# Moving the Q/K projections, rotary products and GpSimd's sums to earlier units of the pipeline, with products summed in place

### What is the reference?

```python
h = onehot(x) @ weight                                   # x: (8, 512) ids, weight: (8000, 256)
Q, K, V = split(layernorm(h) @ W_qkv.T)                  # 16 heads of 16
Q, K = rope(Q), rope(K)                                  # x0*cos - x1*sin, x0*sin + x1*cos
a = softmax(causal(Q @ K.T / sqrt(16))) @ V
h = h + a @ W_o.T
e = argmax(layernorm(h) @ gate_w.T)                      # one expert of 8 for each token
h = h + layernorm(h) + layernorm(h) @ expert_w[e].T
```

### What was edited?

- The four projections move from units 0-1, 2 and 4, 8-9, 11-12 to units 0-1, 2-3, 4-5, 7-8. The turn of the maxima of group 1 moves from unit 5 to 6, and the turn of the previous sequence's last attention group, with its division, from 7 to 10.
- The rotary products of the keys move from units 9 and 12 to 6 and 9. GpSimd's sums move from 6, 7, 13, 14 to 5, 6, 10, 11, its subtractions from 9, 15, 17, 21 to 8, 12, 16, 19. ScalarE's copies move from 9, 12, 16, 20 to 7, 11, 14, 18.
- Queries and keys no longer share one set of product buffers: the products with x0 go straight into `qk`, those with x1 into `turn[:, t]`, and the sum is done in place in `qk`. The wait of the key products for the sums of the queries goes.
- The first parts of the keys are stacked ahead of the last part of the queries and ahead of the maxima of group 2.

```diff
-        turn = sb("turn", [P, 4, S])
+        turn = sb("turn", [P, 2, 2, S])
...
+                    stack(sp, f, 0, 1)
                 max_rows(s, 2)
                 if last:
                     pads(E // 2, E + 1)
                 if not last:
-                    stack(sp, f, 0, 1)
...
             def rope_sum(f, t, eo):
                 pool.wait_ge(turned.sem, turned.at(f, 4 * t + eo + 3))
-                if t == 0:
-                    if low.due(f, 0):
-                        pool.wait_ge(low.sem, low.at(f, 0))
-                nc.gpsimd.tensor_tensor(qk[:, t, eo, :], turn[:, 2 * eo, :], turn[:, 2 * eo + 1, :],
+                nc.gpsimd.tensor_tensor(qk[:, t, eo, :], qk[:, t, eo, :], turn[:, t, eo, :],
                                         ALU.add if eo else ALU.subtract).then_inc(roped.sem, 1)
...
-                        if t in (6, 7):
-                            rope_sum(f, 0, t - 6)
-                        if t == 9:
+                        if t in (5, 6):
+                            rope_sum(f, 0, t - 5)
+                        if t == 8:
                             rest(f, 0)
-                        if t in (13, 14):
-                            rope_sum(f, 1, t - 13)
-                        if t == 15:
+                        if t in (10, 11):
+                            rope_sum(f, 1, t - 10)
+                        if t == 12:
                             low_part(f, 0)
-                        if t == 17:
+                        if t == 16:
                             rest(f, 1)
-                        if t == 21:
+                        if t == 19:
                             low_part(f, 1)
...
-                    if k == 5 and g < G - 1:
-                        max_row(s, g + 1, misc((2, 8, 13)[g]))
+                    if t in (6, 16, 27):
+                        max_row(s, g + 1, misc((3, 8, 13)[g]))
                     if not last:
-                        if t == 9:
+                        if t == 7:
                             high_part(f, 0)
-                        if t == 12:
+                        if t == 11:
                             middle_part(f, 0)
-                        if t == 16:
+                        if t == 14:
                             high_part(f, 1)
-                        if t == 20:
+                        if t == 18:
                             middle_part(f, 1)
...
-            def products(f, t, x_):
+            def products(f, t, x_, bank):
 
                 dve.wait_ge(qk_ps.sem, qk_ps.at(f, 2 * t + x_ + 1))
-                if roped.due(f, 2 * t):
-                    dve.wait_ge(roped.sem, roped.at(f, 2 * t))
+                if low.due(f, 0):
+                    dve.wait_ge(low.sem, low.at(f, 0))
                 for eo in range(2):
-                    nc.vector.tensor_tensor(turn[:, 2 * eo + x_, :], ps[:, misc(4 * t + x_), :],
+                    nc.vector.tensor_tensor((turn if x_ else qk)[:, t, eo, :], ps[:, bank, :],
                                             trig[:, (eo + x_) % 2, :], ALU.mult).then_inc(turned.sem, 1)
...
                         if t in (1, 4):
-                            products(f, 0, t // 4)
-                        if t in (9, 12):
-                            products(f, 1, t // 12)
-                        for piece in {16: (0,), 17: (1,), 18: (2, 3), 20: (4, 5), 22: (6, 7), 23: (8,),
+                            products(f, 0, t // 4, misc(t // 4))
+                        if t in (6, 9):
+                            products(f, 1, t // 9, misc((2, 4)[t // 9]))
...
-                        if t == 7:
-                            divide(b, G - 1, misc(3))
+                        if t == 10:
+                            divide(b, G - 1, misc(5))
...
-                        project_qk(f, 0, 0)
+                        project_qk(f, 0, 0, misc(0))
                     if t == 1 and not last:
                         pe.wait_ge(xt_rdy.sem, xt_rdy.at(f, 2))
-                        project_qk(f, 0, 1)
-                    if t in (2, 4) and not last:
-                        project_qk(f, 1, t // 4)
-                    if t == 5:
-                        if not last:
-                            pe.wait_ge(turned.sem, turned.at(f, 2))
-                        else:
-                            pe.wait_ge(r_step.sem, r_step.at(b, 0))
-                        turn_max(s, 1, misc(2))
-                    if t == 7 and not first:
+                        project_qk(f, 0, 1, misc(0))
+                    if t in (2, 3) and not last:
+                        project_qk(f, 1, t - 2, misc(1))
+                    if t in (4, 5) and not last:
+                        pe.wait_ge(turned.sem, turned.at(f, 2))
+                        project_qk(f, 2, t - 4, misc(2))
+                    if t == 6:
                         if not last:
                             pe.wait_ge(turned.sem, turned.at(f, 4))
                         else:
                             pe.wait_ge(at_rdy.sem, at_rdy.at(b, 3))
-                        turn_out(b, G - 1, misc(3))
-                    if t in (8, 9) and not last:
+                        turn_max(s, 1, misc(3))
+                    if t in (7, 8) and not last:
+                        pe.wait_ge(turned.sem, turned.at(f, 6))
+                        project_qk(f, 3, t - 7, misc(4))
+                    if t == 10 and not first:
                         pe.wait_ge(mt_rdy.sem, mt_rdy.at(s, 2))
-                        project_qk(f, 2, t - 8)
-                    if t in (11, 12) and not last:
-                        if first:
-                            pe.wait_ge(turned.sem, turned.at(f, 4))
+                        turn_out(b, G - 1, misc(5))
+                    if t == 13 and not first:
+                        if not last:
+                            pe.wait_ge(turned.sem, turned.at(f, 8))
                         else:
-                            pe.wait_ge(at_rdy.sem, at_rdy.at(b, G))
-                        project_qk(f, 3, t - 11)
-                    if t == 13 and not first:
+                            pe.wait_ge(r_step.sem, r_step.at(b, 0))
                         pe.wait_ge(at_rdy.sem, at_rdy.at(b, G))
-                        if not last:
-                            pe.wait_ge(turned.sem, turned.at(f, 6))
-                        else:
-                            pe.wait_ge(mt_rdy.sem, mt_rdy.at(s, 2))
                         turn_rows(attn, misc(6), 0, aT_ps)
                     if t == 15 and not first:
-                        if not last:
-                            pe.wait_ge(turned.sem, turned.at(f, 8))
                         turn_rows(attn, misc(7), 1, aT_ps)
                     if t == 16:
                         if first:
-                            pe.wait_ge(turned.sem, turned.at(f, 6))
+                            pe.wait_ge(turned.sem, turned.at(f, 8))
                         else:
                             pe.wait_ge(aT_rdy.sem, aT_rdy.at(b, 1))
                         turn_max(s, 2, misc(8))
                     if t == 18:
                         if first:
-                            pe.wait_ge(turned.sem, turned.at(f, 8))
+                            pe.wait_ge(mt_rdy.sem, mt_rdy.at(s, 2))
                         else:
                             pe.wait_ge(aT_rdy.sem, aT_rdy.at(b, 2))
                         turn_out(s, 0, misc(9))
```

More of the change, by code:

```diff
@@ L179, in tower @@
         tiles = sb("tiles", [1, 2, NT], I32)
-        tw = turn[0:1, :, 0:NT * E]
+        tw = turn[0:1, :, :, :].rearrange("p t e s -> p (t e) s")[:, :, 0:NT * E]
         tn = qk[0:1, 0, :, :].rearrange("p a s -> p (a s)")[:, 0:8 * NT].rearrange("p (a n) -> p a n", n=NT)
@@ L831, in start @@
                 for t in range(2):
-                    products(f, t, 0)
-                    products(f, t, 1)
+                    products(f, t, 0, MB)
+                    products(f, t, 1, MB + 1)
                     for eo in range(2):
                         dve.wait_ge(turned.sem, turned.at(f, 4 * t + eo + 3))
-                        nc.vector.tensor_tensor(qk[:, t, eo, :], turn[:, 2 * eo, :], turn[:, 2 * eo + 1, :],
+                        nc.vector.tensor_tensor(qk[:, t, eo, :], qk[:, t, eo, :], turn[:, t, eo, :],
                                                 ALU.add if eo else ALU.subtract).then_inc(roped.sem, 1)
@@ L862, in body @@
                         if t in (1, 4):
-                            products(f, 0, t // 4)
-                        if t in (9, 12):
-                            products(f, 1, t // 12)
-                        for piece in {16: (0,), 17: (1,), 18: (2, 3), 20: (4, 5), 22: (6, 7), 23: (8,),
+                            products(f, 0, t // 4, misc(t // 4))
+                        if t in (6, 9):
+                            products(f, 1, t // 9, misc((2, 4)[t // 9]))
+                        for piece in {16: (0,), 17: (1,), 18: (2, 3), 21: (4, 5), 22: (6, 7), 23: (8,),
```

(16 more changed lines are left out.)

### What does the profiler show before the change?

The page is one execution under the profiler, slowest core; times in us unless marked ns, Lnnn a source line. Parts: engine busy times, 40 slices in busy tenths (PEclk is TensorE's granted clock), DMA queues, the critical chain, the costliest instruction groups (busy, mean ns, idle before and its releaser), DMA issues.

```text
span 669.5 us, 12265 instructions
## 1 busy us (share of the span) xinstructions
PE 554.8 (83%) x3872; PEld 312.8 (47%) x3873; DVE 457.6 (68%) x1172; ACT 298.3 (45%) x553; POOL 328.0 (49%) x534
## 2 busy tenths in 40 slices
PE   0716987798899899988998999899989998777883
PEld 0313434444554455445544554455445554564562
DVE  3466784778777798787777977797768775454221
ACT  0120563455354555554545555554646566221220
POOL 4100781476238634862386348633662533337553
PEclk9976987798889799988897999798979999798997
DMA  4051340004101320141014201410230161277870
GB/s 121 8 162 39 130 154 32 2 19 127 56 13 61 120 73 33 56 134 44 18 57 130 61 33 58 130 48 36 80 117 27 66 127 20 85 232 222 242 226 25
DMA packets 45211, 57.32 MB, mean 86 GB/s; under 512 B 5713, under 2 KB 35952, under 8 KB 45016
## 3 DMA queue, kind: packets, MB, share of 16 engines
q1 hardware_dynamic: 37502, 40.94, 21.3%
q0 software_dynamic: 6016, 14.05, 5.7%
q10 hardware_dynamic: 1632, 1.57, 0.8%
HBM read 18.76 MB, written 16.07 MB: 52 GB/s over the span
## 4 chain that ended last, share of the span: by engine, by line
PE 55%; DVE 11%; DMA 10%; POOL 8%; issue 8%; ACT 3%; ACTq 1%; SPq 1%; POOLq 1%; DVEq 0%
PE ps L1106 11%; PE ps L1087 9%; PE ps L1070 8%; PE ps L1028 7%; DMA ks<-parts 5%; PE ps L1036 5%; PE ps L1072 3%; PE ps L1019 3%; DVE negm L733 3%; PE ps L1311 2%; PE ps L1053 2%; POOL parts L433 2%; DMA vbuf<-routed_rows 2%; POOL routed_rows L459 2%; PE ps L1116 2%
## 5 line engine op out<-in xcount | busy, mean ns | idle before, releaser
L733 DVE TENSOR_REDUCE negm<-ps 128x1 f32<-128x384 f32 (+3 forms) x352 | 217.9, 636 | 92.2 <-PE ps L1072 91.7
L569 ACT ACTIVATE probs<-ps 128x512 f32<-128x512 f32 (+1 forms) x352 | 191.3, 555 | 148.4 <-PE ps L1087 125.3
L442 POOL TENSOR_SCALAR_AFFINE_SELECT probs<-probs 128x128 f32<-128x128 f32 (+2 forms) x352 | 120.3, 347 | 265.7 <-ACT probs L569 263.1
L1070 PE MATMUL ps<-ks,qs 96*128 96x384 bf16 (+3 forms) x512 | 147.3, 321 | 31.6 <-DMA ks<-parts 28.9
L1087 PE MATMUL ps<-qs,ks 99*128 99x256 bf16 (+3 forms) x512 | 132.8, 312 | 1.2 <-ACT probs L569 1.1
L1072 PE MATMUL ps<-causal,idb 128*128 128x128 bf16 x512 | 106.6, 232 | 0.0
L1106 PE MATMUL ps<-probs,vbuf 128*32 128x512 f32 (+3 forms) x1024 | 104.3, 481 | 2.1 <-POOL probs L442 2.0
L1087 PEld LDWEIGHTS ps<-qs,ks 99*128 99x128 bf16 x512 | 47.7, 100 | 84.7 <-issue 39.0
L1070 PEld LDWEIGHTS ps<-ks,qs 96*128 96x128 bf16 x512 | 52.4, 103 | 68.8 <-issue 38.0
L1028 PE MATMUL ps<-xnT,wqk 128*128 128x512 f32 x128 | 69.8, 638 | 0.7 <-ACT xnT L526 0.7
L526 ACT ACTIVATE xnT<-ps 128x256 f32<-128x256 f32 (+1 forms) x56 | 24.8, 445 | 86.0 <-PE ps L1303 56.5
(11 more groups left out here) (94 smaller groups left out, 675.9 us busy)
## 6 DMA issues: line engine op xcount, KB each, us to landing
qs<-parts SPq DMA_DIRECT2D x96, 128.0 KB
ks<-parts SPq DMA_DIRECT2D x84, 128.0 KB
vbuf<-routed_rows SPq DMA_DIRECT2D x40, 258.0 KB, 3.3
routed_rows<-pad SPq DMA_DIRECT2D x9, 258.0 KB, 5.8
we<-in_w_exp SPq DMA_DIRECT2D x1, 2048.0 KB, 8.8
ks<-parts ACTq DMA_DIRECT2D x12, 128.0 KB
out<-probs,vbuf POOLq DMA_INDIRECT x40, 3.7
wqk<-in_w_qk SPq DMA_DIRECT2D x1, 512.0 KB, 3.6
```

What stands on the lines that cost most here:

```text
L442: nc.gpsimd.affine_select(out=v, in_=v, compare_op=ALU.is_ge, fill=zero, base=0, pattern=[[0, U2[k][2]], [1, P]], channel_multiplier=-1).t ...
L569: nc.scalar.activation(probs[:, n % RING, 0:w], ps[:, S2B + n % 2, 0:w], ACT.Exp, scale=HEAD_DIM ** -0.5).then_inc(exped.sem, 1)
L733: nc.vector.tensor_reduce(negm[:, g % 2, i, h0:h0 + n], ps[:, S1B + at % 3, 0:n * (i + 1) * P].rearrange("p (h w) -> p h w", h=n), AX.X, A ...
L1070: pe.matmul(ps[:, bank, x_ * w:(x_ + 1) * w], q[0:TROWS, hd, i * P:(i + 1) * P], kk[0:TROWS, hd, 0:w], start=True, stop=False)
```

### What were the times without the change?

| | before |
|---|---|
| median of 3 runs | 664.66 us |
| profiled execution: time, span | 671.62 us, 669.5 us |
| TensorE matmul busy | 554.8 us (83%) |
| VectorE busy | 457.6 us (68%) |
| GpSimd busy | 328.0 us (49%) |
| ScalarE busy | 298.3 us (45%) |
| mean granted TensorE clock | 0.916 |

### What happened to the run time?

The edit saved 3.7% of the run time.

The kernel after the change took 641.02 us (median of 10 runs, 637.38 to 649.42) against 665.68 us for the kernel before, timed beside it. The ratio is 0.9626, 95% interval 0.9589 to 0.9663: 24.7 us faster.

The account below looks back on a forecast made before the run. It took TensorE, busy nearly all the time, to be stretched by two waits, for split maxima and stacked keys. Gains of 10 + 12 + 8 less 11 gave 19 us off, about 646 us; it predicted 648 us, range 630 to 666.

Parts of the forecast that it names:

- The wait for the keys: TensorE's wait for stacked keys ahead of unit 26: last key part 2.9 us earlier covers it, about 10 us off.
- The collision on GpSimd: VectorE's last split step held beside GpSimd's `low` subtraction of the queries: subtraction only 1.5 us earlier, so it shrinks, not goes.
- the wait for the maxima: TensorE's first wait in a body, for the split maxima, 25.8 us over the span: falls by about half, 12 us.
- The low clock: TensorE's granted clock of 0.50 behind the wait for the split maxima: perhaps 8 us of it goes.
- The new hold of ScalarE: ScalarE's copy, now in unit 7, waits for query sums and holds exponentials: 1.6 us in seven bodies, 11 us lost.
- The way to the slower side: Collision stays, ScalarE's hold costs 2.5 us a body with a clock fall behind: about 672 us; chance of slower 0.22.

### Why was the prediction right, and which of its steps were not?

Forecast were 648 us, 630 to 666; measured were 641.0 us, a gain of 24.7 us where the sum had 19. The main cause of the gain: the DMAs that stack the next sequence's keys start earlier in a body. Counted from the body's first scores, mean of seven bodies, the first one goes out after 23.5 us instead of 27.1 us and the last one lands after 37.6 us instead of 41.1 us, so that TensorE no longer stops ahead of unit 26, where the scores of the next sequence begin, nor runs at half clock as long. The seven bodies take 432.0 us instead of 459.0 us in the profiles: 8.9 us less idle time of TensorE and 18.1 us less matmul time. With GpSimd's sums and subtractions, ScalarE's copies and the DMA order alone put back to their old units the kernel took 662.8 us (ratio to the kernel before 0.9948, 0.9895 to 1.0), nearly the time before. The earlier projections and the own buffers, which that kernel keeps, bring next to nothing by themselves; the buffers alone gave 670.3 against 666.3 us.

The steps one by one:

- The wait for the keys was to go, 10 us. It did: 10.2 us beside the first one became 0.6 us. But the reason given was wrong. It said that the last key part moves up two units, 2.9 us, and that this covers the wait. With just that move made in the kernel before, the time was 664.3 us (ratio 0.9965, 0.9924 to 1.0006) and the wait 11.2 us. The step that failed is the view of the chain as compute alone. From the first DMA issue of the keys to the last landing it is a stream of DMAs of about 14 us, in the kernel before (14.0), in the kernel after (14.1) and with just that move (14.1), and in the kernel before it starts when ScalarE's high copy of the keys is done, behind the stall at the maxima, and SyncE has sent the maxima. After the change that copy lies ahead of the stall, and the keys' DMAs lie ahead of that of the maxima, and this made room for the last part; the prediction weighs neither. With the high copy early and only the last two steps of the keys late, the stream took 15.8 us and the kernel 651.7 us. So neither half is enough: the tail alone brings about 2 us, which its interval does not tell from nothing, all but the tail 14.9 us, both 24.7 us.
- The collision on GpSimd was to shrink, since the `low` subtraction would be only 1.5 us earlier, and the wait for the maxima to fall by half, 12 us. It fell by 7.3 us, from 25.8 to 18.5. The collision with the subtraction did not shrink: one step of the split is held for 2.07 us beside a subtraction of 2.12 us, as before, only it is another step. What went is a second one, which the prediction had not seen: a step held for 1.21 us beside a rotary sum of 1.27 us, in a wait of 3.2 us that is now 2.1 us. The cause was read rightly: with that subtraction held until the split is through, the step takes 0.21 us. The Trainium skill, "GPSIMD Engine Reference", says in its specifications that GpSimd's interfaces to SBUF are shared with VectorE, with contention where a VectorE instruction has two SBUF inputs or runs in a 2-port performance mode. The trace agrees for two inputs, which the held steps of this body have; in another body of the kernel before a cast with one input was held too, for 2.06 us instead of 0.2 us, and the trace does not show its mode. But the wait is worth little by itself. With the subtraction held like this in the kernel before, the wait for the maxima fell by 10.6 us and the wait for the keys rose by 11.6 us, for 660.6 us in all (ratio 0.9888, 0.9797 to 0.998).
- The low clock was to give back 8 us. This term was far too small: in the seven bodies TensorE's busy time fell by 18.1 us for the same matmuls, with the mean granted clock going from 0.93 to 0.97. By the spans it is 13.3 us, as the last stage of the profiled execution after the change happened to run at a lower clock. The term counted the clock behind the maxima alone, but the stall ahead of unit 26 has gone too: in the kernel before some 14 us at 0.50 followed such stalls, in the kernel after none. The rest went behind the shorter stalls at the maxima and elsewhere.
- The new hold of ScalarE was to cost 11 us. Waits for exponentials rose by 6.5 us, from 1.1 to 7.6 us. The mechanism is as forecast, at 1.4 us where 1.6 had been taken, but in four of the seven bodies alone; in the others it was 0.5 us or nothing.
- The way to the slower side was that the collision stays as it is and the new hold costs 2.5 us a body. The collision did stay, in another step, and the hold came at 1.4 us, but the freed time in the keys' chain outweighed both.

So the sum came close in part by luck: too much for the maxima (12 for 7.3) and for the exponentials (11 for 6.5), too little for the clock (8 for 18.1), and the right size for the keys with a wrong reason. By the profiles, over the whole span: keys 9.6, maxima 7.3, busy time 13.3, less 6.5 for exponentials and 2.0 for products, make 21.7 of the 22.5 us between the spans.

What stays open: how much belongs to the earlier high copy and how much to the new DMA order, as no kernel had one without the other. Also what limits the 14 us of the stream. The busy share of the 16 DMA engines stays near half, and the semaphore of these transfers was raised 9 times for each, where one of a whole tile from HBM was raised 16 times; whether transfers laid out otherwise, or fewer bytes, would shorten the stream was not run. Why the own buffers alone are 0.7% slower is open too.

### What carries over to other kernels?

When a chain of small steps ends in DMAs, look at the whole stream before moving the last link: here it took 14 us from its first issue to its last landing wherever its last link was, unless that came later than the stream could take it, and what counted was when the stream started. When two waits lie on one chain, the gain of removing one is bounded by the slack of the other: here a wait cut by 10.6 us reappeared as 11.6 us further on, and two moves worth 2 and 15 us apart were worth 25 us together. A transfer can stand behind two gates, one in the list of the engine that makes its data and one in the list of the queue that sends it: look at both before moving it. Count a stall of TensorE with the slow matmuls behind it: they were two thirds of the gain in the bodies.

### What did the runs show of the hardware?

- A VectorE operation on a 128x16 tile, 0.17 to 0.22 us alone, takes up to 2.07 us when it starts during a GpSimd tensor_tensor of 2.12 us, and ends with it (within 0.04 us); beside one of 1.27 us it took 1.21 us. Which step of a chain is caught changes with the order; keeping GpSimd off brings it back to 0.21 us.
- DMAs from SBUF to SBUF, here 128 KB each in packets of 1 KB, ran together at about 160 to 180 GB/s in the windows in the middle of a stream, with a busy share of the 16 engines of about 0.53. No window looked at of the stacking shows a share above 0.55.
- Such a stream can end thinly: with the keys' tail early in the kernel before, the traffic fell to 56 and then to 9 GB/s in its last two windows of 2 us, and TensorE waited 2.64 us for this end.
- TensorE's granted clock fell to 0.50 (the 1.2 GHz level) behind stalls of 2.1 us as well as of 3.2 us, though behind those of 2.1 us in three bodies of five alone. Where the stall at the maxima was taken away, the granted clock stayed at 1.00 from 213 to 222 us.
- Runs of one kernel differ with the clock: among those of the kernel after, a mean granted clock of 0.956 goes with 637.4 us and one of 0.943 with 644.8 us. The last stage, with the same instructions, took 97.8 us at a mean granted clock of 0.88 and 103.3 us at 0.81.
